# Edge table of a graph network on Trainium2: strips of 8 destinations, and the one-hots of five pairs made in one operation

### What does this kernel compute?

```python
edge_index = jnp.stack([src, dst])
h = jnp.maximum(_layernorm(x), 0.0)
x = x + gcn(h, edge_index, ...)      # layer 0: three rounds of segment_sum(norm * h[row], col)
...
x = x + layer1(h, edge_index, ...)   # segment_sum(relu(h[src] @ conv_w + conv_b), dst)
x = x + layer2(h, src, dst)          # features scattered from src to dst
x = x + attention(h, edge_attr_16, ..., src, dst)
```

### What does the change do?

`W` becomes 8. With 392 strips there are 794 pairs, run as 20 turns of 40, and 7 tiles of 128 pairs in place of 5. A pair's `q_hot`, its products and its copy have 200 columns in place of 400. The places in the strip are kept like the low bits, so that one operation of VectorE makes the `q_hot` of five pairs, 2000 columns in all; the ten one-hots lie interleaved, and TensorE reads each with a stride of 10 elements (20 bytes). VectorE signals once for five pairs. The edges of the pairs borrow five tiles of the table instead of four, and the transposes in `prepare_pairs` go through five slots of PSUM.

```diff
-W = 16
-STRIPS = -(-(NODES + 1) // W)
+W = 8
+STRIPS = -(-(NODES + 1) // 16) * 16 // W
 COLS = STRIPS * W
+SPACE = 16
...
-LENT = 4
+LENT = 5
+TURNED = 5
...
-        "qT": sb("qT", [P, 2, PAIR_TILES * P]),
+        "qT": sb("qT", [P, PAIR_TILES * P, 2], BF16),
         "lane": sb("lane", [P, P, 2 * HOTS], BF16),
-        "qcol": sb("qcol", [P, QW], BF16),
+        "qcol": sb("qcol", [P, QW, 2 * HOTS], BF16),
...
                 for k in range(PAIR_TILES):
+                    if k >= TURNED:
+                        pe.wait_ge(b_copied, k + 1 - TURNED)
...
-        q_hot = sb("q_hot", [P, HOTS, 2, QW], BF16)
+        q_hot = sb("q_hot", [P, 2, QW, 2 * HOTS], BF16)
...
-                    for k in range(BODY):
-
-                        dve.wait_ge(multiplied, i * BODY + (BODY + k + 1 - HOTS))
-                        if k % HOTS == 0:
-                            lows = loT[:, bass.ds(i * BODY + k, HOTS), :].rearrange("p n s -> p (n s)")
-                            nc.vector.tensor_tensor(lo_hot[:, k // HOTS % 2, :, :], lane[:, :, :], bc(lows, 1, P),
-                                                    ALU.is_equal)
-                        for s in range(2):
-                            at = bass.ds(i * BODY + k, 1)
-                            ins = nc.vector.tensor_scalar(q_hot[:, k % HOTS, s, :], qcol[:, :], qT[:, s, at], None,
-                                                          ALU.is_equal)
-                        ins.then_inc(hot, 1)
+                    for k in range(0, BODY, HOTS):
+                        now = bass.ds(i * BODY + k, HOTS)
+
+                        dve.wait_ge(multiplied, i * BODY + (BODY + k - HOTS))
+                        nc.vector.tensor_tensor(lo_hot[:, k // HOTS % 2, :, :], lane[:, :, :],
+                                                bc(loT[:, now, :].rearrange("p n s -> p (n s)"), 1, P), ALU.is_equal)
+                        nc.vector.tensor_tensor(q_hot[:, k // HOTS % 2, :, :], qcol[:, :, :],
+                                                bc(qT[:, now, :].rearrange("p n s -> p (n s)"), 1, QW), ALU.is_equal
+                                                ).then_inc(hot, 1)
...
-                        pe.wait_ge(hot, i * BODY + (k + 1))
+                        if k % HOTS == 0:
+                            pe.wait_ge(hot, i * (BODY // HOTS) + (k // HOTS + 1))
                         for s in range(2):
-                            nc.tensor.matmul(total, lo_hot[:, k // HOTS % 2, :, k % HOTS * 2 + s], q_hot[:, k % HOTS, s, :],
+                            nc.tensor.matmul(total, lo_hot[:, k // HOTS % 2, :, k % HOTS * 2 + s],
+                                             q_hot[:, k // HOTS % 2, :, k % HOTS * 2 + s],
                                              start=(s == 0), stop=False)
```

More of the change, by code:

```diff
@@ L84 @@
 assert FRONT_TILES * P == FRONT * CW and BACK * CW < (TILES - FRONT_TILES) * P <= FRONT * CW
-LATE = (TURNS_ALL - FETCH1) * TURN // WINDOW // (W // 2)
-assert LATE * (W // 2) * WINDOW == (TURNS_ALL - FETCH1) * TURN and LEFT + LATE <= TILES
-assert TURNS_IN_CHUNK * TURN // WINDOW * 2 <= 2 * W
+LATE = (TURNS_ALL - FETCH1) * TURN // WINDOW // (SPACE // 2)
+assert LATE * (SPACE // 2) * WINDOW == (TURNS_ALL - FETCH1) * TURN and LEFT + LATE <= TILES
+assert TURNS_IN_CHUNK * TURN // WINDOW * 2 <= 2 * SPACE
 assert GORDER >= GSTEPS and GSTEPS <= 256 and (2 * CHUNKS) * (COLS // (2 * CHUNKS)) == COLS
-assert LENT * (COLS + W) >= 4 * 2 * PAIR_TILES * GROUP
+assert LENT * (COLS + SPACE) >= 4 * 2 * PAIR_TILES * GROUP
 assert PAIR_TILES * P >= TURNS * BODY and QW <= 512 and 2 * HALFQ <= 512
@@ L147, in program @@
         with ExitStack() as graph:
-            keep["edges"] = graph.enter_context(nc.sbuf_tensor("edges", [P, TILES, COLS + W], BF16))
+            keep["edges"] = graph.enter_context(nc.sbuf_tensor("edges", [P, TILES, COLS + SPACE], BF16))
             keep["deg"] = graph.enter_context(nc.sbuf_tensor("deg", [P, 3, TILES], F32))
@@ L244, in prepare_pairs @@
         after = prep.enter_context(nc.psum_tensor("after", [P, TILES], F32))
-        tr = prep.enter_context(nc.psum_tensor("tr", [P, PAIR_TILES, 4, P], F32))
+        tr = prep.enter_context(nc.psum_tensor("tr", [P, TURNED, 4, P], F32))
         b_consts, b_cast, b_blank, b_ends, b_node = (sem("b_" + n) for n in "consts cast blank ends node".split())
@@ L248, in prepare_pairs @@
         b_dve, b_pe, b_last, b_coarse, b_groups = (sem("b_" + n) for n in "dve pe last coarse groups".split())
-        b_fine, b_rank, b_after = sem("b_fine"), sem("b_rank"), sem("b_after")
+        b_fine, b_rank, b_after, b_copied = sem("b_fine"), sem("b_rank"), sem("b_after"), sem("b_copied")
         b_rows = [sem("b_rows0"), sem("b_rows1")]
@@ L316, in _ @@
                 for k in range(PAIR_TILES):
+                    if k >= TURNED:
+                        pe.wait_ge(b_copied, k + 1 - TURNED)
                     for s in range(2):
-                        nc.tensor.transpose(tr[:, k, s, :], t1[:, k, s * P:(s + 1) * P], ident[:, :])
-                        ins = nc.tensor.transpose(tr[:, k, 2 + s, :], t2[:, k, s * P:(s + 1) * P], ident[:, :])
+                        nc.tensor.transpose(tr[:, k % TURNED, s, :], t1[:, k, s * P:(s + 1) * P], ident[:, :])
+                        ins = nc.tensor.transpose(tr[:, k % TURNED, 2 + s, :], t2[:, k, s * P:(s + 1) * P], ident[:, :])
                     ins.then_inc(b_pe, 1)
@@ L361, in _ @@
                 dve.wait_ge(b_ends, 1)
-                v.then(nc.vector.tensor_scalar(ends[:, :], ends[:, :], 4, None, ALU.arith_shift_right))
+                v.then(nc.vector.tensor_scalar(ends[:, :], ends[:, :], W.bit_length() - 1, None, ALU.arith_shift_right))
                 nc.vector.tensor_tensor(cut[:, :], ends[:, :], groupI[:, :], ALU.add).then_inc(b_cast, 1)
                 v.add(nc.vector.tensor_copy(lane[:, :, :], bc(laneI[:, :], 2, 2 * HOTS)))
-                v.add(nc.vector.tensor_copy(qcol[:, :], qcolI[:, :]))
+                v.add(nc.vector.tensor_copy(qcol[:, :, :], bc(qcolI[:, :], 2, 2 * HOTS)))
                 dve.wait_ge(b_pe, 1)
@@ L411, in _ @@
                                                       ALU.is_le, ALU.mult))
-                v.then(nc.vector.tensor_scalar(dstg[:, :, :], srcg[:, :, :], 7, 4,
+                v.then(nc.vector.tensor_scalar(dstg[:, :, :], srcg[:, :, :], 7, W.bit_length() - 1,
                                                ALU.arith_shift_right, ALU.logical_shift_left))
@@ L421, in _ @@
                     dve.wait_ge(b_pe, 2 + k)
-                    v.add(nc.vector.tensor_copy(qT[:, :, k * P:(k + 1) * P], tr[:, k, 0:2, :]))
-                    v.add(nc.vector.tensor_copy(loT[:, k * P:(k + 1) * P, :].rearrange("p n s -> p s n"), tr[:, k, 2:4, :]))
+                    some = slice(k * P, (k + 1) * P)
+                    v.add(nc.vector.tensor_copy(qT[:, some, :].rearrange("p n s -> p s n"), tr[:, k % TURNED, 0:2, :]))
+                    nc.vector.tensor_copy(loT[:, some, :].rearrange("p n s -> p s n"), tr[:, k % TURNED, 2:4, :]
+                                          ).then_inc(b_copied, 1)
+                dve.wait_ge(b_copied, PAIR_TILES)
                 dve.wait_ge(b_fine, TILES)
@@ L1107, in _ @@
                     v.add(nc.vector.tensor_tensor(cell, cell, ident[:, 0:w], ALU.subtract))
-                late = fetch.start[:, FETCH1 * TURN:GORDER].rearrange("p (t i g) -> p t i g", i=W // 2, g=WINDOW)
-                v.add(nc.vector.tensor_copy(edges[:, LEFT:LEFT + LATE, COLS:COLS + W].bitcast(I32), late[:, :, :, 0]))
+                late = fetch.start[:, FETCH1 * TURN:GORDER].rearrange("p (t i g) -> p t i g", i=SPACE // 2, g=WINDOW)
+                v.add(nc.vector.tensor_copy(edges[:, LEFT:LEFT + LATE, COLS:COLS + SPACE].bitcast(I32), late[:, :, :, 0]))
                 both = fetch.start[:, :].rearrange("p (n g) -> p n g", g=WINDOW)
@@ L1112, in _ @@
                 v.then(nc.vector.tensor_scalar(back[:, :], back[:, :], SLOTS, None, ALU.add))
-                bits = edges[:, 0:2 * CHUNKS, COLS:COLS + W].bitcast(U8).rearrange("p j (b n) -> p j b n", b=4)
+                bits = edges[:, 0:2 * CHUNKS, COLS:COLS + SPACE].bitcast(U8).rearrange("p j (b n) -> p j b n", b=4)
                 for b in range(2):
@@ L1175, in left @@
         def left(g):
-            at, k = divmod((g - FETCH1 * TURN) // WINDOW, W // 2)
+            at, k = divmod((g - FETCH1 * TURN) // WINDOW, SPACE // 2)
             return edges[:, LEFT + at, COLS + 2 * k:COLS + 2 * k + 2].bitcast(I32)
@@ L1312, in move @@
                     rows = got[r % 2][:, :, :, 0:F + 1].bitcast(I32).rearrange("p (n g) c k -> p n (g c) k", g=WINDOW)
-                    bits = edges[:, j:j + 1, COLS:COLS + W].bitcast(U8).rearrange("p a (b n) -> p (a b) n", b=4)
+                    bits = edges[:, j:j + 1, COLS:COLS + SPACE].bitcast(U8).rearrange("p a (b n) -> p (a b) n", b=4)
```

### Where does the old version spend its time?

One profiled execution on the slowest core, in us unless ns is written; L12 is line 12 of the kernel. 1 busy time (PEld: TensorE's weight loads), 2 busy tenths in 40 slices (PEclk: granted clock), 3 DMA queues, 4 the chain that ended last, 5 costly groups with the idle time before them and its releaser, 6 DMA issues. The chain is left out here.

```text
span 2862.8 us, 36649 instructions
## 1 busy us (share of the span) xinstructions
PE 2295.4 (80%) x7875; PEld 981.0 (34%) x7876; DVE 2253.6 (79%) x3834; ACT 1723.3 (60%) x6804; POOL 1372.1 (48%) x1139
## 2 busy tenths in 40 slices
PE   1488888897839998648999998989989999989850
PEld 0244444335525553312333333333333333333320
DVE  7799999313337770149999999999999999999966
ACT  3377777101101112068888888888888888888823
POOL 6100000003655000077777777777777777777503
PEclk9699999897769999758778888887777888888875
DMA  2000000002768542012222222222222222222113
GB/s 59 13 0 0 0 0 0 2 1 75 221 202 259 169 143 90 17 23 70 71 73 70 69 70 79 70 70 70 88 70 74 70 70 70 79 70 70 63 70 98
DMA packets 118389, 205.68 MB, mean 72 GB/s; under 512 B 53957, under 2 KB 75350, under 8 KB 112350
## 3 DMA queue, kind: packets, MB, share of 16 engines
q1 hardware_dynamic: 76334, 155.82, 15.4%
q0 software_dynamic: 41904, 48.40, 7.1%
HBM read 75.99 MB, written 128.17 MB: 71 GB/s over the span
## 5 line engine op out<-in xcount | busy, mean ns | idle before, releaser
L1710 POOL DMA_INDIRECT hs<-h_table,gix x880 | 1133.3, 1288 | 356.4 <-issue 248.7
L1803 ACT ACTIVATE e<-wps,hs 128x32 f32<-128x32 f32 x5632 | 1017.8, 427 | 183.3 <-PE wps L1734 142.2
L1734 PE MATMUL wps<-w_edge,ef 18*128 18x512 f32 x1760 | 640.4, 813 | 203.1 <-DVE e L1840 105.4
L1756 PE MATMUL slot_sums<-e,ident 128*128 128x512 f32 x1408 | 744.6, 678 | 9.4 <-DVE e L1905 7.0
L1756 PEld LDWEIGHTS slot_sums<-e,ident 128*128 128x128 f32 x1408 | 288.2, 215 | 486.1 <-issue 445.0
L1734 PEld LDWEIGHTS wps<-w_edge,ef 18*128 18x128 f32 x1760 | 180.0, 228 | 618.9 <-ACT e L1803 251.8
L515 ACT CAST edges<-acc 128x400 f32 x600 | 295.2, 492 | 121.6 <-PE acc L502 95.4
L540 POOL DMA_INDIRECT got<-in_edge_rows,start x64 | 70.1, 1095 | 612.5 <-POOLq L794 593.3
L498 PE MATMUL acc<-q_hot,lo_hot 128*128 128x400 bf16 x1200 | 308.0, 339 | 53.8 <-DVE q_hot L472 51.6
L1840 DVE TENSOR_TENSOR e<-wps,hs 128x2048 f32<-128x2048 f32 x132 | 301.6, 2284 | 24.0 <-PE wps L1734 23.9
L472 DVE TENSOR_SCALAR q_hot<-qcol,qT 128x400 bf16<-128x400 bf16 x1200 | 290.5, 316 | 1.4 <-PE acc L502 1.1
(11 more groups left out here) (371 smaller groups left out, 2024.4 us busy)
## 6 DMA issues: line engine op xcount, KB each, us to landing
rows_state<-states SPq DMA_DIRECT2D x44, 1280.0 KB, 4.7
rows_shift<-shifts SPq DMA_DIRECT2D x44, 640.0 KB, 3.0
got_order<-edges_order SPq DMA_DIRECT2D x56, 256.0 KB, 3.1
ef_order<-efT SPq DMA_DIRECT2D x56, 256.0 KB, 3.3
hs<-h_table,gix POOLq DMA_INDIRECT x880
ef<-ef_order SPq DMA_DIRECT2D x44, 320.0 KB, 2.8
edges_order<-got POOLq DMA_DIRECT2D x32, 256.0 KB, 2.5
edges_order<-msg_parts POOLq DMA_DIRECT2D x24, 256.0 KB, 3.5
```

What stands on the lines that cost most here:

```text
L1710: nc.gpsimd.indirect_dma_start(out=hs[u][:, s, :], out_offset=None, in_=d["h_table"], in_offset=bass.IndirectOffsetOnAxis(ap=gix[u][:, s:s ...
L1734: nc.tensor.matmul(wps[:, bank, :], ef[u][k:k + KM, g * P:(g + 1) * P], w[k:k + KM, :], start=True, stop=True).then_inc(a_mult, 1)
L1756: ins = nc.tensor.matmul(sums[:, g % 2, :], ident[:, :], e[u][:, g * SLOTS + c, :], start=(c == 0), stop=(c == SLOTS - 1))
L1803: ins = nc.scalar.mul(e[u][:, s, at], wps[:, bank, at], hs[u][:, s, f:f + 1])
```

### How fast was the old version?

| what | value |
|---|---|
| time, median of 3 runs | 2864.38 us (2861.55 to 2866.25) |
| the profiled execution | 2864.74 us, its span 2862.8 us |
| loop of `fill_edges`, from the first `q_hot` to the last copy back | 121.4 to 507.5 us |
| in 286 to 358 us: PE, DVE, ACT busy | 62.53, 69.63, 54.88 of 72.00 us |
| granted TensorE clock there | 1.00 |
| the same in 72 to 110 us, with PE busy 10.15 of 38.00 us | 0.50 |

### What happened to the run time?

New time over old: 1.123, so slower.

The changed kernel takes 3215.93 us (median of 8 runs, 3214.05 to 3218.24) against 2864.37 us before (8 runs, 2861.55 to 2866.49). The ratio is 1.123, 95% interval 1.122 to 1.124: slower by 351.6 us.

A forecast was written before the change was run, and what follows sets the result against it. The prediction took VectorE to bound the loop that fills the edge table, before and after: 39 us less in the loop, 8 us more in the preparation, so 31 us off, giving 2833 us, range 2812 to 2853.

The forecast's parts named there:

- the price of the stride: TensorE's products in the loop: about 0.085 us per 200 columns if the stride costs nothing, perhaps 0.43 us a pair.
- the one that the prediction named: Smaller form of the slower case, in the loop: the clock falls to 1.2 GHz because TensorE has less to do.
- VectorE and ScalarE were sized right: In the loop: VectorE 2.02 us for five pairs, 323 us for 160 sets; ScalarE's copy 0.32 to 0.35 us.
- The preparation: Work ahead of the loop: more gathers add 7 us and one more tile to clear adds 1 us, 8 together.
- The four gathers of 1.25 us each: Ahead of the loop: four more gathers, started some 2 us later, delay the gathers for the ranks by 7 us.
- one more tile to clear: After the gathers for the ranks, ahead of the loop: clearing one more tile adds 1 us.
- the forecast of the loop: Loop filling the edge table: 323 us of VectorE plus about 20 us idle, 343 us; taken as 347, from 386.
- The other side: Slower kernel, chance 0.16; strongest way: strided moving operand at quarter rate, 0.75 us a pair, loop 600 us, kernel 3086 us.

### Why was the prediction wrong?

The prediction was 2833 us; the time is 3215.93 us. The main cause is the read of the moving operand with a step of 20 bytes. With the same columns read packed and nothing else changed, the kernel took 2900.4 us: 316 of the 352 us are this stride. With strips of 8 and VectorE's ten packed operations for five pairs put back, it took 2920.8 us, still 57 us more than before: the smaller strips did not pay by themselves either.

- **The step that failed: the price of the stride.** The prediction took 0.085 us for a product of 200 columns, at most 0.17 us if the stride doubled it. It took 0.36 us, four times the packed time at 2.4 GHz. The ground given was that the weights are already read with this step, two loads in 0.21 us. That row holds two records that overlap, so it is no rate. The groups of the loop before show single records:

```profile
L498 PEld LDWEIGHTS acc<-q_hot,lo_hot 128*128 128x128 bf16 x1200 | 131.1, 140 | 94.0 <-DVE q_hot L472 68.5 <-issue 1.8
...
L502 PEld LDWEIGHTS acc<-edges,ident_b 128*128 128x128 bf16 x600 | 58.0, 97 | 109.2 <-issue 105.5
```

A strided load took 0.14 us and a packed one 0.10 us, so there was a sign of a price. But it was far too small a sign: at the moving operand's 1.8 ns a column, 128 columns would be 0.23 us. The time of one kind of read did not give that of the other.
- **The clock was taken as 1.00 and was 0.50 through the whole loop.** It is the smaller part: with 120 packed products run just ahead of the loop, so that it began at a granted clock of 1.00, two strided products took 0.70 us instead of 0.72. A pair took 0.81 instead of 0.86 us, which would be 44 us in 800 pairs, but the clock did not stay there, and the kernel took 3235 us, some 20 us of them for those products. It is also no cause of its own, and not the one that the prediction named, that TensorE has less to do: it had more. Begun at 1.00 the clock fell to 0.50 some 6 us after the strided products started, without a pause in TensorE; with the packed read it averaged 0.94 over the loop, with TensorE busy for less of the time (82% by its records). The Trainium skill, page "TensorE: Matmul & The Clock Gate", section "What's actually happening", has it that the clock is low by default and is released by activity. The trace agrees in that packed products raised it; but strided ones brought it down, with TensorE busy for 96% of the time by its records.
- **VectorE and ScalarE were sized right.** Five pairs were forecast at 2.02 us of VectorE and took 2.02 us (0.825 and 1.193); the copy was forecast at 0.32 to 0.35 us and took 0.325. VectorE then waited 412 us for TensorE, so none of this saving reached the end.
- **The preparation was forecast at 8 us more and took 10.5 us more.** The four gathers of 1.25 us each and their later start moved the first gather for the ranks by 5.3 us, and one more tile to clear took 1.3 us; the forecast had 7 and 1 us for them. The rest is the 25 gathers for the ranks, for which the forecast had nothing: they took 3.9 us longer together. Why some of them were slower is not shown.
- **Without the stride the forecast of the loop would still have missed.** It said 343 us, and with the packed read it was 412 us. VectorE's 3.24 us for five pairs had hidden two things. Once in 20 pairs TensorE stopped for 1.4 to 1.8 us, while it loaded the places of the next 20 strips into its registers. Such a pair came 2.10 us after the one before, the others 0.43 us, so 39 stops make about 65 of the 69 us. With TensorE's registers loaded once, ahead of the loop, these stops went and the kernel fell to 2885 us, 15 us less, as shorter stops in ScalarE's copies took their place. And even and odd pairs are two chains, each of product, copy and the next product: by them a pair takes 0.41 us, 2.07 us for five against VectorE's 2.02. So TensorE had no spare pace with which to catch up after a stop. Where VectorE took 2.71 us for five pairs, with its ten operations put back, the same stops added nothing to its 433 us; that this is why the stops count nearly in full is inferred, as no run was free of both kinds of stop.
- **The other side was named, with a chance of 0.16**: a moving operand at a quarter of the rate, 0.75 us a pair and 3086 us. That is the mechanism; the pair took 0.81 us at a clock of 1.00 and 0.86 us at the 0.50 that it had, and 35 us of TensorE's stops came on top.

### What carries over to other kernels?

A layout that gives VectorE one wide operation moves its price to whoever reads it. Before a moving operand of TensorE is read with a stride, count how many of its columns share 16 bytes: at one to 16 bytes a product of 200 columns took 0.35 us where a packed one takes 0.11 at most. And when the slowest engine of a loop is given a third less work, look next at the periodic stops and the chain between the engines, which its slowness had hidden: here the stops alone were 65 us of a loop forecast at 343. Work out the time of that chain for one item, and find the stops in the trace before, ahead of counting the gain.

### What did the runs show of the hardware?

- A moving column of bf16 at a step of 16 or 20 bytes costs about 1.8 ns at a granted clock of 0.50 and of 1.00 alike (0.36 and 0.35 us for 200); at a step of 8 bytes 0.9 ns at 1.00; a step of 4 bytes is free at 0.50 (0.33 us for two products, as packed).
- A load of weights of 128 columns with the same step of 20 bytes took 0.14 us by its record, a packed one 0.10 us, both at a granted clock of 1.00; at 1.8 ns a column it would be 0.23 us.
- TensorE can be busy for 96% of the time in the records and sit at 1.2 GHz for 700 us. Strided products even brought the clock down from 1.00, about 6 us after they began.
- A loop whose engines load 20 addresses at a time into registers stopped TensorE for 1.4 to 1.8 us after every 20 pairs, and the stops went when TensorE loaded them once; before the change this was inside VectorE's time.
